# Part of the probability transposes moved from TensorE to DMA, and all engine lists of a two-layer fp32 kernel laid anew

**Profiler page.** The page is one execution under the profiler, slowest core; times in us unless marked ns, Lnnn a source line. Parts: engine busy times, 40 slices in busy tenths (PEclk is TensorE's granted clock), DMA queues, the critical chain, the costliest instruction groups (busy, mean ns, idle before and its releaser), DMA issues.

```text
span 1491.5 us, 33019 instructions
## 1 busy us (share of the span) xinstructions
PE 1422.3 (95%) x12054; PEld 1049.3 (70%) x12054; DVE 1076.4 (72%) x2371; ACT 784.6 (53%) x1731; POOL 677.3 (45%) x867
## 2 busy tenths in 40 slices
PE   6888999999999899999999899999999999999998
PEld 3446877776777668777778577586857777676875
DVE  5877688766887768888887868685778668686121
ACT  4776778655777677767667343343323342331211
POOL 4555666675566556552111354442525262641211
PEclk8669999999999999999999999999999999999999
DMA  8754554564455453331021010360000000100000
GB/s 229 190 109 107 125 107 112 141 121 105 104 124 111 127 126 97 81 84 38 8 79 48 15 43 16 153 215 24 20 1 23 29 9 1 43 11 12 8 15 15
DMA packets 154499, 112.80 MB, mean 76 GB/s; under 512 B 73882, under 2 KB 137602, under 8 KB 153442
## 3 DMA queue, kind: packets, MB, share of 16 engines
q1 hardware_dynamic: 153100, 110.62, 28.9%
q10 hardware_dynamic: 1238, 0.07, 0.1%
HBM read 75.00 MB, written 19.92 MB: 64 GB/s over the span
## 4 chain that ended last, share of the span: by engine, by line
PE 70%; DVE 13%; SPq 4%; POOL 4%; issue 4%; DMA 3%; ACT 3%; DVEq 0%; POOLq 0%; ACTq 0%
PE ps L1645 12%; PE ps L1817 11%; PE ps L1837 8%; PE ps L1717 7%; PE ps L1660 6%; PE ps L1707 4%; PE ps L1605 4%; PE ps L1730 3%; PE ps L1632 3%; PE ps L1767 2%; DVE xraw L1419 2%; PE ps L1579 2%; PE ps L1608 2%; PE ps L1710 1%; SPq L869 1%
## 5 line engine op out<-in xcount | busy, mean ns | idle before, releaser
L1817 PE MATMUL ps<-x3h,w1gu 128*128 128x256 f16 x1792 | 299.3, 274 | 5.6 <-DVE prod L1489 3.9
L1249 DVE TENSOR_REDUCE nmax<-ps 128x1 f32<-128x384 f32 (+3 forms) x352 | 221.2, 635 | 73.9 <-PE ps L1710 70.2
L1114 ACT ACTIVATE pth<-ps 128x512 f16<-128x512 f32 (+1 forms) x352 | 196.5, 559 | 118.9 <-PE ps L1717 115.6
L1120 ACT ACTIVATE Pe<-ps,nmax 128x256 f32<-128x256 f32 (+3 forms) x512 | 246.2, 532 | 22.1 <-DVE nmax L1249 22.0
L1817 PE MATMUL ps<-x3l,w1gu 128*128 128x256 f16 x896 | 245.1, 274 | 0.0
L1244 DVE TENSOR_TENSOR ptl<-ps,pth 128x512 f16<-128x512 f32 (+1 forms) x352 | 218.0, 632 | 25.8 <-ACT pth L1114 24.0
L1717 PE MATMUL ps<-identf,Pe 128*128 128x128 f32 x1280 | 204.9, 280 | 0.6 <-ACT Pe L1120 0.4
L1817 PEld LDWEIGHTS ps<-x3h,w1gu 128*128 128x128 f16 x1792 | 176.1, 98 | 29.9 <-DVE prod L1489 5.6
L1024 POOL TENSOR_TENSOR int1l<-prod,int1h 128x256 f16<-128x256 f32 x112 | 97.1, 876 | 161.8 <-ACT int1h L1206 161.7
L1717 PEld LDWEIGHTS ps<-identf,Pe 128*128 128x128 f32 x1280 | 142.5, 144 | 31.5 <-issue 6.8
L1707 PE MATMUL ps<-kT,qT 128*128 128x256 f16 (+3 forms) x512 | 139.9, 307 | 10.5 <-ACT Pe L1120 10.2
(11 more groups left out here) (246 smaller groups left out, 3355.1 us busy)
## 6 DMA issues: line engine op xcount, KB each, us to landing
w1gu<-w_gu SPq DMA_DIRECT2D x7, 1024.0 KB, 8.9
x_dram<-xr SPq DMA_DIRECT2D x18, 256.0 KB, 2.0
xr<-in_x SPq DMA_DIRECT2D x16, 256.0 KB, 5.0
x2a<-x_dram SPq DMA_DIRECT2D x4, 1024.0 KB, 5.6
vq<-in_q1g SPq DMA_DIRECT2D x28, 128.0 KB, 2.4
vz<-in_z1g SPq DMA_DIRECT2D x28, 128.0 KB, 3.0
vs<-in_s1g SPq DMA_DIRECT2D x28, 128.0 KB, 3.4
w_gu<-vh SPq DMA_DIRECT2D x56, 64.0 KB, 1.7
```

The costliest lines, as they stand in the source:

```text
L1114: act.activation(pth[:, u % 3, 0:g * w], ps[:, 2 + u % 2, 0:g * w], ACT.Copy).then_inc(sem("pth"), 1)
L1120: ins = act.activation(Pe[:, u % 2, x * w:(x + 1) * w], ps[:, u % 2, x * w:(x + 1) * w], ACT.Exp, bias=nmax[:, u % 4, x:x + 1])
L1249: dve.tensor_reduce(nmax[:, u % 4, 0:g], ps[:, u % 2, 0:g * w].rearrange("p (g w) -> p g w", g=g), AX, ALU.max, negate=True).then_inc(sem( ...
L1817: ins = pe.matmul(ps[:, bank, piece * H2:piece * H2 + H2], w1gu[:, j // 2, 2 * piece + pw, k, cols], px[:, k, h * H2:h * H2 + H2], start=( ...
```

**Starting point.**

| what | value |
| --- | --- |
| median of 3 runs (lowest, highest) | 1489.48 us (1488.11, 1490.54) |
| the profiled execution, its own time | 1493.29 us |
| its span, first to last instruction | 1491.5 us |
| instructions | 33019 |
| granted TensorE clock, mean | 0.972 |
| busy: TensorE, VectorE, ScalarE, GpSimd | 1422.3, 1076.4, 784.6, 677.3 us |
| attention, first to last row maximum | 37.8 to 812.6 us |
| attention of tiles 13 to 15 begins | 629.1 us |

**Computes.**

```python
# layer 0: causal attention, 32 query heads, 8 key/value heads, head dim 16, RoPE
q, k, v = h @ Wq.T, h @ Wk.T, h @ Wv.T
out = softmax(mask(rope(q) @ rope(k).T / sqrt(16))) @ v
x1 = layernorm(h + out @ Wo.T)
# layer 0: feed-forward, 4-bit weights (groups of 128), inner size 1376
x2 = layernorm(x1 + (silu(x1 @ gate) * (x1 @ up)) @ down)
# layer 1: down to 128, two passes of a bidirectional state space block ("hydra"), up to 512;
# its recurrence and its convolution run along the first axis, of length 4
x3 = layernorm(x2 + gated(up(hydra(hydra(gelu(down(x2)))))))
# layer 1: feed-forward, 4-bit values in int32, inner size 1792
y  = layernorm(x3 + (silu(x3 @ gate1) * (x3 @ up1)) @ down1)
```

**Patch.** It has four parts.

1. Of the units of tiles 13 to 15, those with head number mod 4 in 0, 1, 2 (72 units, `PT_DMA`) are no longer transposed by TensorE. ScalarE copies `Pe` to fp16 into a staging buffer `stp` of three (`p_hi`), GpSimd subtracts for the low half (`p_lo`), and one DMA transpose on SP's queue writes both halves, turned, into `pt`. `pt` has six buffers of both halves and replaces `pth` and `ptl` for all units. `exp` of the unit after next waits for `p_lo` instead of `ptr`.
2. Keys are staged once. The query heads are re-ordered so that the heads of one 32-row group share a key half; `kT` and `stk` have half their size, `dk` moves 128x1024, `k_lo` makes two subtractions and `st_hi` two copies of 128x128 instead of 128x256. `k_lo` and `dk` now come ahead of `q_lo` and `dq`.
3. `HALF` is now 0, 1, 4, 5, 8, 9, 10, 11, 2, 3, 12, 13, 14, 15, 6, 7, and `LATE` holds 2, 3, 6 and 7. `FFN0_AT` and `CH1_AT` have new values.
4. The planner has other lengths, a model of the DMA queue, and a wait of its own for each engine. All lists are new by that.

```diff
+def group_of_head(h):
+    return NKV // 2 * (h % 2) + h // 2 // NREP
+NPT, NST = 6, 3
+PT_TILES, PT_HEADS = (13, 14, 15), (0, 1, 2)
+LO_POOL = (12, 13, 14, 15)
-LATE = (6, 7)
-HALF = [t for t in range(NT) if t not in LATE] + list(LATE)
+HALF = [0, 1, 4, 5, 8, 9, 10, 11, 2, 3, 12, 13, 14, 15, 6, 7]
+LATE = (2, 3, 6, 7)
+PT_DMA = [u for u in range(NUNIT) if UNITS[u][0] in PT_TILES and UNITS[u][3] % 4 in PT_HEADS]
-STAGE = ("tq0", "tq1", "tk0", "tk1")
+STAGE = ("tq0", "tq1", "tk0")
...
+        if u in PT_DMA:
+            A("ACT", "p_hi", u, 170 + 0.8 * c, [("exp", u), ("pt", PT_DMA[m - NST]) if m >= NST else None], u)
+            if t in LO_POOL:
+                A("POOL", "p_lo", u, 200 + 1.95 * c, [("p_hi", u)], u)
...
+            ready = A("SP", "pt", u, 300 + 3.5 * c, [("p_lo", u), ("pv", u - NPT) if u >= NPT else None], u)
...
+            if e == "SP":
+                queue = max(queue, t + SP_ISSUE.get(name[0], 450)) + ns
+                end = queue + LANDING
...
-SLACK, GAP = 150, 0
+SLACK = {"PE": 500, "ACT": 40, "DVE": 40, "POOL": 40, "SP": 150}
+LANDING = 1400
+LAP = {"PE": 0, "ACT": 120, "DVE": 120, "POOL": 100}
-CH1_AT = [CH0_AT[-1] + 6 + 3 * c for c in range(NC1)]
+CH1_AT = [CH0_AT[-1] + 6 + 4 * c for c in range(NC1)]
-FFN0_AT = [(-20, 165), (90, 131), (135, 226), (260, 265), (265, 377), (373, 604), (374, 568), (568, 898)]
+FFN0_AT = [(31, 166), (95, 267), (223, 343), (320, 399), (365, 485), (470, 694), (717, 774), (762, 824)]
...
-        kT = lb("kT", [P, NKV * 2, KSLOT * P], F16)
+        kT = lb("kT", [P, NKV, KSLOT * P], F16)
-        pth = lb("pth", [P, 3, 512], F16)
-        ptl = lb("ptl", [P, 3, 512], F16)
+        pt = lb("pt", [P, NPT, 1024], F16)
+        stp = lb("stp", [P, NST, 1024], F16)
...
+        def probabilities_lo(engine, name, u):
+            _, _, w, _, g = UNITS[u]
+            c, n = w * g, PT_NO[u] % NST
+            engine.wait_ge(sem("p_hi"), PT_NO[u] + 1)
+            engine.tensor_tensor(stp[:, n, c:2 * c], Pe[:, u % 2, 0:c], stp[:, n, 0:c], ALU.subtract).then_inc(sem(f"p_lo_{name}"), 1)
...
+        def sp_turn(sp, u):
+            _, _, w, _, g = UNITS[u]
+            c, at = w * g, u % NPT
+            low_made(sp, sem, u)
+            if u >= NPT:
+                sp.wait_ge(sem("pv"), u - NPT + 1)
+            sp.dma_start_transpose(out=pt[:, at, 0:2 * c].rearrange("p (a n) -> p a n", n=P), in_=stp[:, PT_NO[u] % NST, 0:2 * c]).then_inc(sem(f"ld_pt{PT_NO[u] % NST}"), 16)
...
+            if kind == "p_hi":
+                n = PT_NO[u]
+                act.wait_ge(sem("exp"), u + 1)
+                if n >= NST:
+                    pt_turned(act, sem, PT_DMA[n - NST])
+                act.activation(stp[:, n % NST, 0:g * w], Pe[:, u % 2, 0:g * w], ACT.Copy).then_inc(sem("p_hi"), 1)
             if kind == "exp":
                 act.wait_ge(sem("nmax"), u + 1)
-                if u >= 2:
-                    act.wait_ge(sem("ptr"), u - 1)
+                if u >= 2 and u - 2 in PT_DMA:
+                    low_made(act, sem, u - 2)
+                elif u >= 2:
+                    act.wait_ge(sem("ptr"), PT_NO[u - 2] + 1)
...
             if kind == "pv":
-                pe.wait_ge(sem("ptl"), u + 1)
+                if u in PT_DMA:
+                    pt_turned(pe, sem, u)
+                else:
+                    pe.wait_ge(sem("ptl"), PT_NO[u] + 1)
```

More of the change, by code:

```diff
@@ L174, with low_made, pt_turned, w1_landed @@
 NC1 = len(CH1)
+PT_DMA = [u for u in range(NUNIT) if UNITS[u][0] in PT_TILES and UNITS[u][3] % 4 in PT_HEADS]
+PT_PE = [u for u in range(NUNIT) if u not in PT_DMA]
+PT_NO = {u: n for part in (PT_DMA, PT_PE) for n, u in enumerate(part)}
+LO_NO = {u: n for x in (True, False) for n, u in enumerate(u for u in PT_DMA if (UNITS[u][0] in LO_POOL) == x)}
+def low_made(engine, sem, u):
+    engine.wait_ge(sem("p_lo_pool" if UNITS[u][0] in LO_POOL else "p_lo_dve"), LO_NO[u] + 1)
+def pt_turned(engine, sem, u):
+    engine.wait_ge(sem(f"ld_pt{PT_NO[u] % NST}"), 16 * (PT_NO[u] // NST + 1))
+def w1_landed(n):
+    return 32 * len(range(n, NC0, NPK)) + 16 if n < NPK else 16
 NLD1A, NLD1B = 12, 4
@@ L285, in way_in @@
         A("POOL", "qk", t, 2000, [("qk_s", t)], r)
[L286 removed]
+        A("ACT", "st_hi", t, 1750, [("qk", t)] + (staged(t - 1) if t else []), r)
+        A("POOL", "k_lo", t, 800, [("st_hi", t)], r, chain="q_lo")
         A("POOL", "q_lo", t, 2200, [("st_hi", t)], r)
[L288 removed]
         if t not in PE_STAGED:
[L290 to L291 removed]
+            for kind, lo, free in (("dk", "k_lo", k_after(t)), ("dq", "q_lo", q_after(t))):
+                A("SP", kind, t, 4000 if kind == "dq" else DK_NS, [(lo, t), ("score", free - 1) if free else None], r)
             return
@@ L322, in way_out @@
         A("DVE", "x1_sum", t, 690, [e], r, frees=("wo", t))
-        A("DVE", "bn1", t, 1100, [("x1_sum", t), ("x1", t - 2) if t >= 2 else None], r)
+        A("DVE", "bn1", t, 1300, [("x1_sum", t), ("x1", t - 2) if t >= 2 else None], r)
         A("POOL", "rstd1", t, 600, [("bn1", t)], r - 4)
@@ L367, in hydra @@
         stored = [("x2_store", TURN[ORDER[l, s]]) for l in range(NB)]
-        A("SP", "x2a", s, 5000, stored + ([("c1_tr", (s - 1, l)) for l in range(NB)] if s else staged(NT - 1)), R0)
+        A("SP", "x2a", s, 3600, stored + ([("c1_tr", (s - 1, l)) for l in range(NB)] if s else staged(NT - 1)), R0)
         if s == 0:
-            A("SP", "weights_a", 0, 9000, [("x2a", 0)], R0)
+            A("SP", "weights_a", 0, 5500, [("x2a", 0)], R0)
             A("DVE", "consts_a", 0, 300, [("weights_a", 0)], R0)
@@ L476, in place @@
         at = dict(START_AT)
+        queue = 0.0
         when = {}
@@ L537, in place @@
                 for b in held.pop(self.frees[name]):
[L538 removed]
+                    free[b] = end + SLACK["PE"]
             for x in next_.get(name, ()):
@@ L541, in place @@
                 other = self.steps[x][0] != e
-                when[x] = max(when.get(x, 0.0), end + (SLACK + LATE_BY.get(x[0], 0) if other else GAP if e != "SP" else 0))
+                when[x] = max(when.get(x, 0.0), end + (SLACK[self.steps[x][0]] + LATE_BY.get(x[0], 0) if other else 0))
                 if left[x] == 0:
@@ L995, in pool_stream @@
                     pool_job(pool, kind, key)
+                if kind == "p_lo":
+                    probabilities_lo(pool, "pool", key)
                 if kind == "w0_lo":
@@ L1513, in dve_stream @@
                     dve_attention(dve, own, kind, key)
+                if kind == "p_lo":
+                    probabilities_lo(dve, "dve", key)
                 if kind == "deq":
@@ L1604, in pe_proj @@
                 k = piece
-                pe.matmul(ps[:, bank, :], xT[:, k, :], wqkv[:, k, 0:512], start=(k == 0), stop=(k == KD - 1))
+                pe.matmul(ps[:, bank, :], xT[:, k, :], wqkv[:, k, 0:512].rearrange("p (v h c) -> p h v c", v=2, c=HD), start=(k == 0), stop=(k == KD - 1))
                 return
```

184 lines of the change are left out of this document (97 added, 87 removed).

**After the run.** New time over old: 0.9773, so faster.

The changed kernel takes 1455.5 us (median of 4 runs, 1453.4 to 1458.8), the kernel before 1489.9 us on the same chip (4 runs, 1488.1 to 1490.5): ratio 0.9773, 95% interval 0.975 to 0.9796. A later job gave 0.9758 (0.9734 to 0.9781). 1456.6 was forecast. The profiled execution took 1453.4 us and stands 2 us under its median, where that of before stood 3.4 to 3.8 above; so the two traces differ by 39.9 us of span and the medians by 34.4.

What follows compares the result with a forecast made beforehand. TensorE, busy 95% of the span, was taken as the bound. Transposes -29.0, keys staged once -0.9, transfer waits +2 and ring of x -5 sum to -32.9 us, giving 1456.6 us from a 1489.5 median; range 1438 to 1478 us.

Steps and rivals of the forecast that it cites:

- Transposes, -29.0: Attention of tiles 13 to 15: 264 transposes leave TensorE at 0.11 us each, -29.0 us.
- if the order still keeps TensorE fed: Condition for matmul work removed after 125 us to shorten the span by nearly as much.
- Waits for the transfers, +2: Turned units of tiles 13 to 15: TensorE waits for DMA transposes landing in about 3 us, +2 us.
- The late-transfer rival: Tiles 13 to 15: transposes land late, up to 7.6 us, and three staging buffers hold units back; 1524 us, chance 0.09.
- None of this is on the path as long as TensorE has filler: Tiles 13 to 15: ScalarE copies and GpSimd's 77 us of added subtractions stay hidden behind TensorE's other work.
- The GpSimd rival: Last tiles: GpSimd has 181 us of work in a 155 us stretch and stalls TensorE; 1469 to 1480 us, chance 0.13.
- End of the attention, 719 us: Attention of tiles 13 to 15 ends near 719 us, not 813, as 63 us of feed-forward matmuls move behind it.
- about 65: Sign of being right: TensorE's total idle time over the whole span is about 65 us.
- Ring of x, -5: 475 to 550 us: early x1 stores of tiles 2 and 3 release loads of 10 and 11; -5 us, bounds 0 to -11.
- the main term: The -29.0 us for 264 transposes taken off TensorE in the attention of tiles 13 to 15.
- 1443: Greater-gain rival: new lists also close gaps at 813 to 1000 and all of 475 to 550 us; 1443 us, chance 0.10.
- 1469 us: Low end of the case where GpSimd becomes the bound in the last tiles, 1469 to 1480 us, chance 0.13.

Runs made afterwards that it cites:

- lo_longer: Changed kernel, instruction lists fixed, GpSimd's low half of each turned unit made in four pieces, some 0.45 us longer: 1473.9 us, ratio 0.9879.
- old_halves: Changed kernel with order of halves, late tiles, feed-forward 0 and layer 1 weight-chunk ranks as before, lists laid anew: 1495.4 us, ratio 1.0007.
- old_halves_tuned: Changed kernel with order of halves, late tiles and weight-chunk ranks as before, but feed-forward 0 rank pairs searched for it: 1481.4 us, ratio 0.9908.
- before_tuned: Kernel before with the new planner's lengths and queue model and rank pairs searched for it, no operation changed: 1483.2 us, ratio 0.9919.
- pe_back: Changed kernel, instruction lists fixed, score product run twice more per turned unit to put back TensorE's removed 28.5 us: 1484.6 us, ratio 0.9938.
- pe3_fixed: Changed kernel, instruction lists fixed, three exponential buffers instead of two and five of turned probabilities instead of six: 1464.6 us, ratio 0.9794.
- old_plan: Changed kernel with the planner's lengths, waits and queue model as before, lists laid anew: 1483.6 us, ratio 0.9932.
- before_new_plan: Kernel before with the new planner's lengths, waits and queue model, its own old ranks: 1528.6 us, ratio 1.0231.
- no_turn: Changed kernel with no unit turned by DMA, lists laid anew with the changed kernel's ranks: 1522.7 us, ratio 1.0182.

**Why the prediction was right, point by point.**

**Transposes, -29.0: right for this kernel.** 264 are gone; as much matmul time put back at fixed lists costs 26 us, and with the transposes left in and ranks of their own it is 27. The 0.11 us read from the distance of starts was the right price; the row's 280 ns would have said 74. What the prediction set as a condition, "if the order still keeps TensorE fed", is no small one: in the old order of halves the same step brought 2 us.

**Waits for the transfers, +2: right in the kernel as it stands.** TensorE waits 0.9 us for them at most. A whole unit of six or eight blocks lands 3.3 us after its issue. The Trainium skill, "VectorE: DVE Perf Modes", section "The three transpose paths", gives 1309 ns for a 128x128 block by DMA; eight times that is 10.5 us, an estimate. The trace does not agree: 3.3 us from issue to landing. The late-transfer rival had its longest landing (7.5 us against 7.6) and no effect.

**"None of this is on the path as long as TensorE has filler": too bold.** The GpSimd rival named the place and the engine: GpSimd at 72% (70% foretold) and the last tiles 205 us long against 155 that I wanted. Of its sum, 76.6 us of low halves came (77 foretold) and 33.0 us of layer 1's weights (58 foretold). It costs little in the changed kernel: TensorE is idle 4.1 us of the 205. I take it that this is so because the lists were laid for it; of the 30 us beyond, 17 arrived (lo_longer).

**End of the attention, 719 us: wrong, 767.** I had counted on 444 gate/up matmuls moving past it; 48 did:

```profile
767.00:1451.00 684.00, 78.01 (x660) 66.04 (x658) 0.99 0.11 38
...
767.00:1451.00 684.00, 45.75 (x198) 19.50 (x198) 0.99 0.11 38
```

660 start after 767 us where 612 started after 813, and 198 down in both. The filler came forward into the attention, and without turning and with the same ranks the attention does end at 719 us; so it is the turned units, longer in the planner's reckoning, that draw it there. Total idle time of TensorE is 72.6 us against the "about 65" foretold.

**Ring of x, -5: the stretch regained it, but not by the step I named, and the new order is not needed for it.** I had read the loads at 491 to 500 us before as those of tiles 10 and 11, released by the early stores of tiles 2 and 3. They are not: in the trace of before the loads of tiles 10 and 11 go out at 360.6 and 372.9 us, right behind the x2 stores of tiles 2 and 3, and the store at 491.2 us on the earlier trace rows is that of tile 4. So staging x1 of 2 and 3 early did move loads forward (198.8 and 273.6 us now, behind the two x1 stores), but the ones near 500 us were held by tiles 4, 5 and 7. These come earlier as well; the half of tiles 4 and 5 is now the second in the list of halves, not the third. SP from 405 to 480 us, x1 store L878 of tile 7, x2 stores L874 of tiles 4 and 5, loads L869:

```profile
432.40 0.41 SPq L878 DMA_DIRECT2D x_dram<-xr  x1
...
436.60 0.33 SPq L869 DMA_DIRECT2D xr<-in_x  x1
...
450.49 0.33 SPq L874 DMA_DIRECT2D x_dram<-xr  x1
...
453.28 0.43 SPq L869 DMA_DIRECT2D xr<-in_x  x1
...
465.08 0.32 SPq L874 DMA_DIRECT2D x_dram<-xr  x1
...
468.62 0.33 SPq L869 DMA_DIRECT2D xr<-in_x  x1
```

The last load goes out at 468.6 us, where it went at 518.5 before, and 475 to 550 regained about the full 11 us of its bound: idle 8.4 to 2.2, clock 0.93 to 1.00. In the runs with the old order of halves the last load goes out at 518.4 (old_halves), 554.2 (old_halves_tuned) and 549.8 us (before_tuned). Yet the last two have no thin stretch there, old_halves_tuned first, then before_tuned:

```profile
475.00:550.00 75.00, 74.77 (x779) 57.24 (x777) 61.13 (x124) 57.02 (x151) 48.14 (x79) 1.00 0.44 113
475.00:550.00 75.00, 75.00 (x774) 61.40 (x772) 48.86 (x104) 46.93 (x127) 49.85 (x82) 1.00 0.46 120
```

So other ranks fill the stretch even while the loads come late: a late load need not stall TensorE where its list holds other work. And idle time moved: 125 to 475 us lost 6 us in the changed kernel, and 13 and 12 us in these two. The term's cause was misread, and its size in the span is not shown.

**The early clock: a term I did not have.** I costed the first 125 us at nothing. In the profiled execution 25 to 125 us ran at 0.89; in the second profiled execution of the same kernel:

```profile
25.00:125.00 100.00, 88.35 (x509) 50.14 (x509) 74.47 (x134) 69.77 (x157) 58.28 (x59) 0.75 0.58 140
```

0.75, and that execution's span is 8 us longer (1459.6). With the lists held fixed the three altered runs show 0.86 (pe_back), 0.85 (lo_longer) and 0.80 (pe3_fixed); the kernel before showed 0.69 in its one trace. So one trace says little about the size of this. Over all timed runs of the last job the mean clock was 0.967 to 0.979 before (median 0.973) and 0.978 to 0.984 after (median 0.983). Among runs of the kernel before, 0.967 took 1499.0 us and 0.979 took 1489.7: 0.8 us for 0.001, but with scatter (0.977 took 1483.7 and 1493.0). A line through the runs of before in each of the four later jobs gives 0.7 to 1.0 us for 0.001. The change's 0.010 thus goes with about 8 us, an estimate, and a third of it is no early clock at all: 475 to 550 us went from 0.93 to 1.00, which is 0.0035 of the mean. In the first 125 us it is the planner's lengths that raise the clock, as old_plan and before_new_plan show, and not the keys. Which of the lengths does it was not tried.

So the sum: -26 to -29 for the transposes, +1 for the waits, about -8 that goes with the clock, the thin stretch's share in it, and the rest, within 2 us either way, unassigned: -34. My -32.9 had the main term right. The remaining -5 was right in size by luck: its named cause moved loads that were not the late ones, the clock term that came in its place was costed at nothing, and the order of halves that it belonged to may decide whether the main term arrives at all. None of the rivals' times came: 1443 and 1469 us both lie 13 us off.

**What to carry to other kernels.**

Where one engine is busy 95% of the span through all stages, price what leaves it by the distance between starts; that is what can be had, and whether it arrives depends on the order (27 us in one, 2 in another here). Where lists are laid out by a planner with tuned ranks, never judge a part by taking it out and relisting: here that read +62 us for a part that cost 27 with ranks of its own; either hold the lists fixed and add the cost back, or retune for each variant. And measure a part in more than one surrounding: the worth of two parts need not add up. A chain that is hidden may still have little slack: add half a microsecond to it before calling it free.

**What the runs showed that was not expected.**

The same kernel is granted different clocks from one execution to the next (0.75 and 0.89 from 25 to 125 us), with spans 8 us apart; a pair of single traces can mislead by as much. The 72 small DMA transposes raised the DMA engines' busy share to 75% in their stretch, from 20% before and 23% in no_turn, though the queue's 86 us of transfer in 205 us had let me expect some 40% more; SP is held 1.24 us for 128x1024, while 128x2048 took 1.8: the issue does not halve with the size.
